# A post-norm attention and expert layer: x turned a slot sooner with its bound multiplied on GpSimd, a second slot in new order, and the last pairs' products, norms and outputs in later tiles

## The chip, the cores and the metric

One core of a Trainium2 chip. The time is that of one execution on the device in microseconds; the median of three runs counts.

## The reference

One layer on x of shape (4, 512, 128): causal attention with 16 heads of 64, a residual and a layer norm, then a mixture of 8 experts of which each token takes 2, again with a residual and a layer norm.

```python
q = jnp.einsum('qdh,bcd->bhcq', Q, x) * sq
k = jnp.einsum('qdh,bcd->bhcq', K, x) * sq
v = jnp.einsum('vdh,bcd->bhcv', V, x) * sv
att = jnp.einsum('bhcq,bhCq->bhcC', q, k) / d_query
p = jax.nn.softmax(jnp.where(causal, att, -jnp.inf), axis=-1)
y = jnp.einsum('bhcC,bhCv->bhcv', p, v)
z = jnp.einsum('dvh,bhcv->bcd', W, y) * (math.sqrt(d_embed / d_value) / num_heads)
x = _layernorm(x + z)
# experts: probs = softmax(x @ Wg), the two largest, weighted to a sum of 1 (combine)
h = jax.nn.relu(jnp.einsum('nd,edf->enf', x, W1))
out = jnp.einsum('ne,end->nd', combine, jnp.einsum('enf,efd->end', h, W2))
x = _layernorm(x + out)
```

## The kernel before

Each engine has its own program, written out by hand in `post_ln_layer`, and they are tied by semaphores alone. Two lists in common fix the order: `slot_uses(s)` for the 32 slots of attention (4 batches times 8 pairs of heads) and `tile_uses(i)` for the 64 tiles of the experts (4 batches times 16 tiles of 128 hidden columns). Each entry is one use of a PSUM bank, such as `("x", b)` (x of batch b turned by TensorE), `("q", n)`, `("k", n)` and `("v", u)` (projections), `("b", i)` (a value bound), `("y", n)` (the pair's result turned), `("z", b)`, `("t", b)`, `("l", b)`, `("c", b)` (a batch's attention output, its norm turned, its gate logits, its gate weights) and `("o", b)` (the expert output turned). `BANKS` gives each use its bank; all uses of a bank follow each other, each waiting for the eviction of the last. Most of them alternate between the two halves of `ps_m`.

Operands are split in a high and a low part, and products run in three passes. ACT evicts the high part of a bank (`high`, L614) and VectorE the low part after it (`low`, L811; L792 for v).

**A slot s.** TensorE makes the scores of pair s in three pieces (L1087, L1092), and in between projects q and k of pair s + 1 and one v unit, makes the value products of pair s - 2 (`values`, L1114 to L1116), turns y of pair s - 3 and adds that pair's `z_product`. VectorE takes the maxima (L834, L839), ACT the exponentials (L625) and the high halves of p, GpSimd the low parts of p: `low_23(s - 1)` (L470, L474) and then `low_01(s)` (L461). SyncE turns p by DMA transposes into `p_t` (L355); values of a pair wait for it, and for `y_done` of the head before, since `norm` (L846, L851) must have read the one bank `ps_y`.

**The value bound.** v is scaled before it is rounded to 16 bits. For that VectorE takes the largest magnitude of x per row (`x_tops`, L814) and of V per half (`v_tops`, L818), and multiplies them (`bounds`, L824, two operands in SBUF); TensorE sums over rows with a matmul against ones (L1051) and VectorE makes `v_size` and `v_scale`. Batches 1 to 3 are turned in `MIDDLE` at slots 5, 13 and 21 and bounded in the same slot (`BOUND_IN`). x of batches 2 and 3 is loaded by SyncE behind the transposes of slot 10 and 18 (L403), when the residual of two batches before has been read.

**The tiles.** Tile i: TensorE makes `up(i)`, the uses of the tile, and `down(i - 3)`. ACT and VectorE evict the hidden tile (L730, L967). For each expert VectorE multiplies the product by the gate row `c_row` (`scale_out`, L904, at every second tile from 4 on) and GpSimd adds it up (`sum_out`, L517). The gate rows are made per batch: logits, the two largest, `gates_a` to `gates_c` on GpSimd, a turn on TensorE (L1173), and a DMA to DRAM, from which SyncE spreads each row over all partitions (`load_c`, L385). It does so after the transposes of the last pair. The last three pairs' values, y turns and z products run in the first tiles, beside the experts. GpSimd makes the inverse root (`root`) and the norms (`normalise`, L532).

Of the kernel before, what the change touches and what calls it, by code (L numbers as in the profile page):

```python
# [14 lines left out]
P = 128  # L15
# [7 lines left out]
def post_ln_layer(nc, x, Q, K, V, W, Wg, W1, W2, out):  # L23
# [90 lines left out]
    for i in range(B * FT):  # L114
# [8 lines left out]
                ("K", 1): "z", ("W", 0): "z", ("W", 1): "z"}  # L123
# [34 lines left out]
    with ExitStack() as ctx:  # L158
# [122 lines left out]
        def bound_place(i):  # L281
            b, halves = bound_of(i)
            return ps_y[:, QT * VW + halves.start:QT * VW + halves.stop]
# [14 lines left out]
        top_step, scale_done = sem("top_step"), sem("scale_done")  # L298
# [20 lines left out]

        def bound_made(i):  # L320
            return 3 + 2 * i
# [15 lines left out]
        with nc.Block() as block:  # L337
# [90 lines left out]
            def _(pool):  # L428
# [28 lines left out]

                def low_01(n):
# [101 lines left out]
                for g in range(EXPERTS):  # L560
                    b, e = g // E, g % E
                    late = 1 if b == 0 else 0
                    if g == E + 1:
                        root(B - 1)
                    if g in (E + 2, E + 3):
                        normalise(B - 1, (2 * (g - E - 2), 2 * (g - E - 2) + 1))
# [10 lines left out]
                    early = 2 if b + 1 == B else 0  # L577
                    if b >= 1 and e == 5 - early:
                        root(B + b - 1)
                    if b >= 1 and e in (6 - early, 7 - early):  # L580
                        normalise(B + b - 1, (2 * (e + early - 6), 2 * (e + early - 6) + 1))
# [4 lines left out]
            def _(act):  # L586
# [101 lines left out]
                for s in range(NP):  # L688
# [19 lines left out]
                    if s < 2:  # L708
                        for use in AFTER_K[s]:
                            high(use)  # L710
                    exps(s, 2)
                    if s == 2:
                        for use in AFTER_K[s]:
                            high(use)
                    high_2(s)
                    for use in late_uses(s):
# [569 lines left out]
```

## Time and profile before

| | us |
|---|---|
| median of 3 runs (lowest, highest) | 440.63 (436.11, 441.99) |
| the profiled execution | 437.08 |
| its span | 435.2 |
| TensorE busy | 401.6 (92%) |
| VectorE busy | 334.5 (77%) |
| GpSimd busy | 301.7 (69%) |
| ACT busy | 291.1 (67%) |

Mean granted clock of TensorE 0.966. Attention ends and the tiles begin at about 310 us; the last matmul ends at 427.6. In the views PE is TensorE, DVE VectorE, POOL GpSimd, SP SyncE. Idle time is put in brackets behind the instruction that ended it, with the releaser.

### The profile page before, as it was taken

The numbers are of one execution on the slowest core, as the hardware profiler recorded it, in microseconds if no ns is written. First come the engines' busy times: TensorE is split into PE (matmuls) and PEld (weight loads), VectorE is DVE, ScalarE is ACT, GpSimd is POOL, SyncE is SP. The second block draws the span as 40 slices with busy tenths as digits, with TensorE's granted clock in tenths as the row PEclk, the third lists the DMA queues.
The fourth block names the chain that finished last, engine by engine and source line by source line (L and its number), as shares of the span: only waits on it lengthen the run. The fifth ranks groups of instructions, "written<-read, shape, count | busy, mean of one in ns | idle before, by whom it ended". The sixth has DMA issues, their size and how long they took to land. (4 is left out here: it accounts for less than half of the span.)

```text
span 435.2 us, 11512 instructions
## 1 busy us (share of the span) xinstructions
PE 401.6 (92%) x4308; PEld 308.4 (71%) x4308; DVE 334.5 (77%) x754; ACT 291.1 (67%) x554; POOL 301.7 (69%) x290
## 2 busy tenths in 40 slices
PE   7987997999999799999899999999797997999992
PEld 7765775777777577777577777778475785887881
DVE  1687777788888798888869888888836677687774
ACT  3497785888888488888758798889742443534440
POOL 2167574788767479997838997889993446838582
PEclk9999898999999899999969999999989999999997
DMA  7239766669998689997937988899895122232421
GB/s 178 65 57 154 148 128 124 117 128 169 153 168 146 120 122 170 173 172 152 192 71 143 171 159 162 158 189 162 179 167 162 50 82 75 90 107 84 112 73 49
DMA packets 178710, 57.43 MB, mean 132 GB/s; under 512 B 167040, under 2 KB 174208, under 8 KB 178464
## 3 DMA queue, kind: packets, MB, share of 16 engines
q1 hardware_dynamic: 178512, 56.12, 67.1%
q10 hardware_dynamic: 144, 0.59, 0.6%
q8 instruction: 35, 0.57, 0.5%
q14 instruction: 19, 0.16, 0.1%
HBM read 13.64 MB, written 1.11 MB: 34 GB/s over the span
## 5 line engine op out<-in xcount | busy, mean ns | idle before, releaser
L625 ACT ACTIVATE p<-ps_s,top 128x128 f32<-128x128 f32 (+3 forms) x256 | 117.5, 532 | 38.0 <-DVE top L839 37.8
L474 POOL TENSOR_TENSOR ph<-p,ph 128x896 f16<-128x896 f32 x64 | 121.4, 1897 | 24.9 <-ACT ph L640 20.0
L834 DVE TENSOR_REDUCE top_raw<-ps_s 128x2 f32<-128x256 f32 (+3 forms) x128 | 102.0, 818 | 32.2 <-PE ps_s L1092 32.1
L1087 PE MATMUL ps_s<-kt,qt 64*128 64x128 f32 (+3 forms) x768 | 92.3, 353 | 1.3 <-ACT p L625 0.7
L1087 PEld LDWEIGHTS ps_s<-kt,qt 64*128 64x128 f32 x768 | 58.4, 189 | 29.2 <-issue 11.6
L730 ACT ACTIVATE qt<-ps_s 128x512 fp32r<-128x512 f32 x64 | 38.2, 598 | 58.3 <-PE ps_s L334 58.1
L1114 PE MATMUL ps_y<-v,p_t 128*128 128x66 f16 x640 | 67.1, 197 | 5.7 <-DMA p_t<-ph 3.0
L1114 PEld LDWEIGHTS ps_y<-v,p_t 128*128 128x128 f16 x640 | 58.5, 99 | 17.7 <-issue 11.4
L1115 PE MATMUL ps_y<-v,p_t 128*128 128x64 f16 x640 | 66.5, 195 | 0.0
L1116 PE MATMUL ps_y<-v,p_t 128*128 128x66 f16 x640 | 66.4, 196 | 0.0
L470 POOL CAST ph<-p 128x512 f16<-128x512 f32 x64 | 39.0, 610 | 38.4 <-ACT p L625 38.4
L967 DVE SCALAR_TENSOR_TENSOR kt<-ps_s,qt 128x512 fp32r<-128x512 f32 x64 | 44.1, 689 | 24.2 <-ACT qt L730 21.8
L461 POOL TENSOR_TENSOR ph<-p,ph 128x768 f16<-128x768 f32 x32 | 52.9, 1653 | 12.1 <-ACT ph L635 12.1
L517 POOL TENSOR_TENSOR acc<-acc,part_out 128x512 f32<-128x512 f32 x27 | 34.8, 1290 | 35.9 <-DVE part_out L904 35.6
L1116 PEld LDWEIGHTS ps_y<-v,p_t 128*128 128x128 f16 x640 | 59.5, 99 | 0.0
L1115 PEld LDWEIGHTS ps_y<-v,p_t 128*128 128x128 f16 x640 | 59.5, 100 | 0.0
L334 PE MATMUL ps_s<-xh,w 128*128 128x512 f32 x192 | 55.3, 396 | 0.0
L334 PEld LDWEIGHTS ps_s<-xh,w 128*128 128x128 f32 x192 | 35.8, 188 | 8.5 <-POOL xh L484 0.3
L1092 PE MATMUL ps_s<-half_b 64*128 64x64 bf16 (+1 forms) x512 | 33.8, 210 | 0.0
L334 PE MATMUL ps_m<-xt,wk 128*128 128x512 f32 x96 | 31.6, 438 | 1.3 <-DVE v L792 1.3
L851 DVE SCALAR_TENSOR_TENSOR y<-ps_y,v_size,r_sum 128x256 f32<-128x256 f32 x64 | 31.0, 484 | 2.3
L334 PE MATMUL ps_m<-xt,wq 128*128 128x512 f32 x96 | 31.6, 438 | 0.0
(155 smaller groups left out, 763.6 us busy)
## 6 DMA issues: line engine op xcount, KB each, us to landing
c_row<-c_rows SPq DMA_DIRECT2D x32, 256.0 KB, 3.2
x_nat<-in_L_attn_x_dram SPq DMA_DIRECT2D x4, 256.0 KB, 3.4
p_t<-ph SPq DMA_TRANSPOSE x64, 5.1
w_raw<-in_L_ffn_W_dram SPq DMA_DIRECT2D x8, 128.0 KB, 2.8
out_dram<-x SPq DMA_DIRECT2D x3, 256.0 KB, 3.6
q_raw<-in_L_attn_Q_dram ACTq DMA_DIRECT2D x1, 512.0 KB, 5.8
k_raw<-in_L_attn_K_dram SPq DMA_DIRECT2D x1, 512.0 KB, 7.7
v_raw<-in_L_attn_V_dram SPq DMA_DIRECT2D x1, 512.0 KB, 5.1
```

Source lines behind the costliest of these rows:

```text
L334: last = nc.tensor.matmul(dst, w_parts[a], m_parts[b], start=start and k == 0, stop=stop and k == 2)
L461: pool.tensor_tensor(ph[:, n % 2, :, 1, cols], p[:, n % 2, :, cols], ph[:, n % 2, :, 0, cols], ALU.subtract).then_inc(lo_01, 1)
L470: pool.tensor_copy(ph[:, n % 2, h, 0, last], p[:, n % 2, h, last]).then_inc(hi_3, 1)
L474: pool.tensor_tensor(ph[:, n % 2, h, 1, cols], p[:, n % 2, h, cols], ph[:, n % 2, h, 0, cols], ALU.subtract).then_inc(lo_23, 1)
L625: nc.scalar.activation(p[:, n % 2, h, Q_AT[q]:Q_AT[q] + w], ps_s[:, (3 * n + k) % 2, h, S_AT[q]:S_AT[q] + w], ACT.Exp, bias=top[:, n % 2, ...
L730: nc.scalar.activation(hid_hi[i % HID_RING], up_bank[i % UP_RING], ACT.Relu).then_inc(hid_hi_done, 1)
L834: nc.vector.tensor_reduce(top_raw[:, n % 2, q, :, 0], ps_s[:, (3 * n + k) % 2, :, S_AT[q]:S_AT[q] + w], AX.X, ALU.max, negate=True).then_i ...
L967: nc.vector.scalar_tensor_tensor(out=hid_lo[i % HID_RING], in0=up_bank[i % UP_RING], scalar=0.0, in1=hid_hi[i % HID_RING], op0=ALU.max, op ...
L1087: nc.tensor.matmul(banks[h][:, S_AT[q]:S_AT[q] + w], qt[rows[h], n % 2, a, q * P:w], kt[rows[h], n % 2, c, 0:w], start=i == 0, stop=False)
L1114: nc.tensor.matmul(o1, hi, v1[b % 2][:, j, head, :], start=j == 0, stop=False)
L1115: nc.tensor.matmul(o, hi, v2[b % 2][:, j, head, :], start=False, stop=False)
L1116: ins = nc.tensor.matmul(o1, lo, v1[b % 2][:, j, head, :], start=False, stop=j == q)
```

## The change

- x of batches 1, 2 and 3 is turned in slots 4, 12 and 20 instead of 5, 13 and 21. `x_tops` follows at the end of these slots on VectorE, and `bounds` moves to GpSimd, at the start of the slot in which TensorE uses it (5, 13, 21), ahead of `low_23`.
- Slots 0 to 3: v1 and v3 are evicted by ACT ahead of the last exponentials of their slots. The bound of V's second half, its top and W's first half move from slot 1 and 2 behind the last scores of slot 2; the bounds of batch 0 move from bank y to bank z. W's second half moves to slot 3.
- Tiles: values of pair 30 at tiles 3 and 5 (1 and 2 before), of pair 31 at 10 and 12 (8 and 9); y turns at 8 and 15 (7 and 12); z products at 10 and 17 (9 and 14); z of the last batch turned at 21 (17), with its spreads, moments, root and norm one to three tiles or steps later. The output of batch 0 is turned at tile 29 (25); those of 1 and 2 keep their places.

```diff
-    MIDDLE = {b * HP - 3: [("x", b)] for b in range(1, B)}
-    AFTER_K = {0: [("Q", 1), ("K", 1)], 1: [("V", 1), ("W", 0)], 2: [("v", 4), ("W", 1)]}
-    BOUND_IN = {2: 1, HP - 3: 2, 2 * HP - 3: 3, 3 * HP - 3: 4}
+    MIDDLE = {3: [("W", 1)], HP - 4: [("x", 1)], 2 * HP - 4: [("x", 2)], 3 * HP - 4: [("x", 3)]}
+    AFTER_K = {0: [("Q", 1), ("K", 1)], 1: [("V", 1)], 2: [("b", 1), ("v", 4), ("W", 0)]}
+    BOUND_IN = {HP - 3: 2, 2 * HP - 3: 3, 3 * HP - 3: 4}
+    OUT_AT = {1: 13, 2: 9, 3: 5}
-        uses = {0: [("y", NP - 3)], 2: [("c", 0)], 7: [("y", NP - 2)], 12: [("y", NP - 1)],
-                FT + 1: [("z", B - 1)]}.get(i, [])
+        uses = {0: [("y", NP - 3)], 2: [("c", 0)], 8: [("y", NP - 2)], 15: [("y", NP - 1)],
+                FT + 5: [("z", B - 1)]}.get(i, [])
-        if b >= 1 and f == (9 if b + 1 < B else 5):
+        if b >= 1 and f == OUT_AT[b]:
+    VALUES_AT = {3: (NP - 2, 0), 5: (NP - 2, 1), 10: (NP - 1, 0), 12: (NP - 1, 1)}
-                ("K", 1): "z", ("W", 0): "z", ("W", 1): "z"}
+                ("K", 1): "z", ("W", 0): "z", ("b", 0): "z", ("b", 1): "z"}
...
# GpSimd
+                def bounds(i):
+                    b, halves = bound_of(i)
+                    pool.wait_ge(top_done, tops_of(i))
+                    pool.tensor_scalar(v_bound[:, b, halves], v_top[:, halves], V_TOP, x_top[:, b:b + 1], ALU.mult,
+                                       ALU.mult).then_inc(bound_done, 1)
+                bounds(0)
                 for s in range(NP):
+                    if s in BOUND_IN:
+                        bounds(BOUND_IN[s])
...
+                    if s == 2:
+                        bounds(1)
...
-                    if g == E + 1:
-                        root(B - 1)
-                    if g in (E + 2, E + 3):
-                        normalise(B - 1, (2 * (g - E - 2), 2 * (g - E - 2) + 1))
+                    if g == E + 2:
+                        root(B - 1)
+                    if g in (E + 3, E + 4):
+                        normalise(B - 1, (2 * (g - E - 3), 2 * (g - E - 3) + 1))
...
# ACT
-                        for use in AFTER_K[s]:
+                        for use in AFTER_K[s] + late_uses(s):
                             high(use)
...
# VectorE
                     for use in MIDDLE.get(s, []):
                         low(use)
-                        x_tops(use[1])
-                        bounds(BOUND_IN[s])
                     maxima(s, 1)
+                    if s == 2:
+                        v_tops(1)
...
+                    if s + 1 in BOUND_IN:
+                        x_tops(BOUND_IN[s + 1] - 1)
...
-                    if i in (1, 2):
-                        norm(NP - 2, i - 1)
-                    if i in (8, 9):
-                        norm(NP - 1, i - 8)
+                    if i in VALUES_AT:
+                        norm(*VALUES_AT[i])
...
# TensorE
-                    pe.wait_ge(top_step, bound_made(i))
+                    pe.wait_ge(bound_done, i + 1)
...
-                    if i in (2, 9, 14):
-                        z_product({2: NP - 3, 9: NP - 2, 14: NP - 1}[i])
+                    if i in (2, 10, 17):
+                        z_product({2: NP - 3, 10: NP - 2, 17: NP - 1}[i])
```

## Rows read from the trace of the kernel before

**Rows 1.** What TensorE waited for: us in total, times, longest us

```profile
PE ps_y L1051 <- issue: 6.7, 3, 2.3
...
PE ps_y L1114 <- DVE y L851: 2.8, 2, 1.9
PE ps_m L334 <- DVE v L792: 2.5, 2, 1.3
```

**Rows 2.** Windows of 5 us: busy us (instructions) per engine, granted clock, DMA

```profile
70.00:75.00 5.00, 4.38 (x41) 2.96 (x42) 3.04 (x7) 1.63 (x3) 0.51 (x1) 0.66 0.84 157
...
220.00:225.00 5.00, 5.00 (x46) 3.97 (x46) 2.58 (x6) 2.33 (x5) 0.61 (x1) 0.57 0.31 58
...
365.00:370.00 5.00, 2.18 (x13) 1.48 (x12) 2.75 (x7) 1.26 (x3) 3.75 (x8) 1.00 0.19 54
```

**Rows 3.** Timeline of slot 5, three engines: start us, length us, instruction [idle before]

```profile
66.40 0.66 PE L1061 MATMUL ps_m<-ident,x_nat 128*128 128x128 f32 x4 [0.18 <-DVE v L792]
...
68.33 0.68 DVE L814 TENSOR_REDUCE x_top<-xt 128x1 f32<-128x512 f32 x1
69.16 1.36 DVE L824 SCALAR_TENSOR_TENSOR v_bound<-v_top,x_top 128x2 f32<-128x2 f32 x1 [0.15 <-DVE x_top L814]
...
68.87 1.64 POOL L461 TENSOR_TENSOR ph<-p,ph 128x768 f16<-128x768 f32 x1
```

**Rows 4.** Timeline of VectorE: first maximum of slots 4, 5, 6, 12, 14, 20, 22

```profile
55.98 1.02 DVE L834 TENSOR_REDUCE top_raw<-ps_s 128x2 f32<-128x256 f32 x2 [0.96 <-PE ps_s L1092]
...
64.46 1.02 DVE L834 TENSOR_REDUCE top_raw<-ps_s 128x2 f32<-128x256 f32 x2 [0.95 <-PE ps_s L1092]
...
77.91 1.02 DVE L834 TENSOR_REDUCE top_raw<-ps_s 128x2 f32<-128x256 f32 x2 [0.94 <-PE ps_s L1092]
...
129.59 1.02 DVE L834 TENSOR_REDUCE top_raw<-ps_s 128x2 f32<-128x256 f32 x2 [0.93 <-PE ps_s L1092]
...
151.62 1.02 DVE L834 TENSOR_REDUCE top_raw<-ps_s 128x2 f32<-128x256 f32 x2 [1.96 <-PE ps_s L1092]
...
203.31 1.02 DVE L834 TENSOR_REDUCE top_raw<-ps_s 128x2 f32<-128x256 f32 x2 [0.93 <-PE ps_s L1092]
...
226.59 1.02 DVE L834 TENSOR_REDUCE top_raw<-ps_s 128x2 f32<-128x256 f32 x2 [2.04 <-PE ps_s L1092]
```

**Rows 5.** Groups of GpSimd by line and shape: count | busy us, mean ns | idle

```profile
L474 POOL TENSOR_TENSOR ph<-p,ph 128x896 f16<-128x896 f32 x64 | 121.4, 1897 | 24.9 <-ACT ph L640 20.0
...
L493 POOL TENSOR_SCALAR gate<-gate 128x4 f32<-128x4 f32 x4 | 0.9, 234 | 0.4
```

**Rows 6.** SyncE's copies of x2, x3: issue times, then KB, us to landing

```profile
129.00 0.58 SPq L403 DMA_DIRECT2D x_nat<-in_L_attn_x_dram  x1
...
x_nat<-in_L_attn_x_dram SPq DMA_DIRECT2D x1, 256.0 KB, 3.2
...
202.82 0.58 SPq L403 DMA_DIRECT2D x_nat<-in_L_attn_x_dram  x1
...
x_nat<-in_L_attn_x_dram SPq DMA_DIRECT2D x1, 256.0 KB, 3.6
```

**Rows 7.** Timeline of the first tiles: SyncE, VectorE and TensorE

```profile
309.80 13.77 SPq L355 DMA_TRANSPOSE p_t<-ph  x4
...
325.65 4.44 SPq L385 DMA_DIRECT2D c_row<-c_rows  x5
...
329.05 0.69 DVE L904 TENSOR_TENSOR acc<-ps_s,c_row 128x512 f32<-128x512 f32 x1 [3.12 <-DMA c_row<-c_rows]
...
315.10 0.20 PE L1114 MATMUL ps_y<-v,p_t 128*128 128x66 f16 x1 [2.53 <-DMA p_t<-ph]
...
330.49 0.33 PE L1124 MATMUL ps_m<-ident,y 128*128 128x128 f32 x1 [1.93 <-DVE logit L785]
```

**Rows 8.** Timeline of tiles 25 to 27: VectorE and TensorE

```profile
367.25 0.69 DVE L773 TENSOR_TENSOR res<-ps_m,x 128x512 f32<-128x512 f32 x1 [2.46 <-POOL x L532]
...
369.30 0.49 PE L1173 MATMUL ps_y<-ident,comb 128*8 128x128 f32 x3 [2.82 <-POOL comb L508]
```

More of the change, by code:

```diff
@@ L282, in bound_place @@
             b, halves = bound_of(i)
+            if b == 0:
+                return ps_z[:, halves]
             return ps_y[:, QT * VW + halves.start:QT * VW + halves.stop]
@@ L316, in wait_apart, with tops_of @@
             eng.sem_inc(wait_carrier, 1)
-        def bound_made(i):
-            return 3 + 2 * i
+        def tops_of(i):
+            return i + 2
         def bound_of(i):
@@ L576, in _ @@
                         x_low(b + 1)
[L577 to L581, printed above, removed]
+                    if g == E + 2:
+                        root(B - 1)
+                    if g in (E + 3, E + 4):
+                        normalise(B - 1, (2 * (g - E - 3), 2 * (g - E - 3) + 1))
+                    for done in range(1, B):
+                        first = done * E + OUT_AT[done] // 2 + 1
+                        if g == first:
+                            root(B + done - 1)
+                        if g in (first + 1, first + 2):
+                            normalise(B + done - 1, (2 * (g - first - 1), 2 * (g - first - 1) + 1))
                     sum_out(g)
@@ L712, in _ @@
                     if s == 2:
-                        for use in AFTER_K[s]:
+                        for use in AFTER_K[s][1:]:
                             high(use)
@@ L716, in _ @@
                     for use in late_uses(s):
+                        if s < 2:
+                            continue
                         if use[0] == "v":
@@ L742, in _ @@
                         split_w({0: 5, 2: 6, 5: 7}[i])
-                    if i == 15:
+                    if i == FT + 3:
                         take_col(B - 1)
@@ L814, in x_tops @@
                     nc.vector.tensor_reduce(x_top[:, b:b + 1], xt[:, b, 0, :], AX.X, ALU.max,
-                                            apply_absolute_value=True).then_inc(top_step, 1)
+                                            apply_absolute_value=True).then_inc(top_done, 1)
                 def v_tops(half):
                     nc.vector.tensor_reduce(v_top[:, half:half + 1], wv[:, 0, half * BANK:(half + 1) * BANK], AX.X,
-                                            ALU.max, apply_absolute_value=True).then_inc(top_step, 1)
-                def bounds(i):
-                    b, halves = bound_of(i)
-                    wait_apart(dve, top_step, bound_made(i) - 1)
-                    nc.vector.scalar_tensor_tensor(out=v_bound[:, b, halves], in0=v_top[:, halves], scalar=V_TOP,
-                                                   in1=x_top[:, b:b + 1].to_broadcast([P, halves.stop - halves.start]),
-                                                   op0=ALU.mult, op1=ALU.mult).then_inc(top_step, 1)
+                                            ALU.max, apply_absolute_value=True).then_inc(top_done, 1)
                 def maxima(n, k):
@@ L911, in _ @@
                 v_tops(0)
-                bounds(0)
                 for s in range(NP):
@@ L951, in _ @@
                         low(use)
-                        if use == ("V", 1):
-                            v_tops(1)
-                            bounds(1)
                     if s >= 2:
@@ L990, in _ @@
                         invert(b + 1)
-                    if i == FT + 3:
+                    if i == FT + 6:
                         spreads(B - 1)
+                    if i == FT + 7:
                         moments(B - 1)
-                    if b >= 1 and f == (11 if b + 1 < B else 7):
-                        spreads(B + b - 1)
-                    if b >= 1 and f == (13 if b + 1 < B else 9):
-                        moments(B + b - 1)
+                    for done in range(1, B):
+                        if i == done * FT + OUT_AT[done] + 2:
+                            spreads(B + done - 1)
+                        if i == done * FT + OUT_AT[done] + 4:
+                            moments(B + done - 1)
                 scale_out(EXPERTS - 2)
@@ L1129, in z_product @@
                     pe.wait_ge(m_low, low_at(("y", n)))
-                    if n == 0:
-                        pe.wait_ge(m_low, low_at(("W", 1)))
+                    if c in (0, 4) and n < HP:
+                        pe.wait_ge(m_low, low_at(("W", c // 4)))
                     elif c == 0:
@@ L1247, in _ @@
                         give(use)
-                    if i in (1, 2):
-                        values(NP - 2, i - 1)
-                    if i in (8, 9):
-                        values(NP - 1, i - 8)
-                    if i in (2, 9, 14):
-                        z_product({2: NP - 3, 9: NP - 2, 14: NP - 1}[i])
+                    if i in VALUES_AT:
+                        values(*VALUES_AT[i])
+                    if i in (2, 10, 17):
+                        z_product({2: NP - 3, 10: NP - 2, 17: NP - 1}[i])
                     if i >= LAG:
```

4 lines of the change are left out of this document (2 added, 2 removed).

## The prediction

> **What bounds the kernel now.** I read the page's first part first: TensorE has by far the largest busy share (the table above). Its queue is the path, so only the places where it stands still, or runs at the lower clock, are worth anything. The view of what TensorE waited for names these places [rows 1]; the windows of 5 us show the granted clock beside them [rows 2]; the timeline shows who is late.
>
> Three waits stand in front of L1051, the matmul of the value bound in slots 5, 13 and 21: 6.7 us in all [rows 1]. In slot 5 x is turned at 66.40, its top is done at 69.01, and then a VectorE multiplication of 128x2 takes 1.36 us, until 70.52, when GpSimd's L461 ends as well (70.51) [rows 3]. TensorE stood still from about 68.5. Right behind it the clock falls: 0.66 over 70 to 75 [rows 2], as 3.4 us at 1.2 GHz and the rest at 2.4 GHz give it; that costs a TensorE with work up to 1.7 us.
>
> What such a place costs in all is read from the start of one slot to that of another (VectorE's first maximum) [rows 4]. A plain slot takes 64.46 - 55.98 = 8.48. Slots 4 and 5 take 77.91 - 55.98 = 21.93, slots 12 and 13 22.03, slots 20 and 21 23.28, where two plain slots would take 16.96.
>
> **The change, part by part.**
>
> *x a slot earlier, the bound on GpSimd (slots 4/5, 12/13, 20/21).* The same instructions are issued; only the multiplication changes engine. Top and bound are now made between the two slots, some 3 us before L1051, so that wait goes, and the fall of the clock with it. What stays is the x turn, 0.58 (from 66.40 to the next scores, a little under the 0.66 of its row [rows 3]), and about 0.22 for L1051, estimated at full clock. New: x waits for the bank of the last v unit, as it does now, 0.18 [rows 3], say 0.2. VectorE takes on x's low part and its top, the top 0.68 [rows 3] and the low part as much, 1.36 in a slot where it has 0.95 free [rows 4] and which grows by 0.8 to 1; it fits in sum, but k's low part, on which the next scores wait, comes later, and I put 0.3 on the path. ACT's 0.6 for x goes into gaps of over 1 us. Slots 4 and 5 then take 16.96 + 0.58 + 0.22 + 0.2 + 0.3 = 18.26: gain 3.7. Bounds: 4.0 with VectorE hidden, 2.6 with the whole 1.36 on the path.
>
> On GpSimd the bound waits for the top, with low_23 of the last pair queued behind it: about 1.3 us later than now. The bound itself is small (a 128x4 tensor_scalar there takes 0.23), but low_23's subtraction is long, 1.90 [rows 5], and SyncE's transposes wait for it, and the values a slot later for those. Counted along the timeline p_t still lands some 1.3 us ahead of its use, so I put nothing. Without that cover it is up to 1.3 per place.
>
> *x2 and x3 come late.* SyncE's copies of x2 and x3 into x_nat are not moved: issued at 129.00 and 202.82, landed 3.2 and 3.6 later, at 132.2 and 206.4 [rows 6]. The x turn would want them 1.94 into slots 12 and 20 (66.40 less 64.46), at 131.53 and 205.25 [rows 3, 4]. So TensorE waits 0.7 and 1.2, with ACT, VectorE and the next scores in order behind it. Bounds: 0, if later slack takes it up, and 1.5 each, with VectorE's delay paid too. I take 0.75 and 1.3. Slots 12 and 13: 18.26 + 0.75 = 19.0, gain 3.0. Slots 20 and 21: 18.26 + 1.3 = 19.56, gain 23.28 - 19.56 = 3.7.
>
> *Slots 0 to 3.* V1's top, its bound and W0's low part leave VectorE's way to pair 2, and v1 and v3 are evicted ahead of the last exponentials of their slots. That takes most of the two waits on v (2.5) and of the longer wait on y (1.9) [rows 1], together 4.4. New waits, estimated by counting along the timeline: the bound of half 1 now stands on TensorE between the two value products of pair 0, and on GpSimd behind pair 1's two subtractions of 1.90 [rows 5], 1.2; W0, in the same bank, waits for the bound's eviction, which is queued on VectorE behind norm(0, 0), 0.55; W1 in slot 3, 0.3. Net 4.4 - 2.05 = 2.35. Bounds: 0.5, if the clock falls there too, and 4.4.
>
> *Last pairs in later tiles.* Now TensorE waits 2.53 for p_t of pair 30 at 315.10 [rows 7]. In tiles 3 and 5 the values find it landed, and c0, z(29), t1 and up and down products go ahead; c0 reaches ACT some 5 us sooner, counted along the timeline. But SyncE is taken by four transposes until 323.57 (309.80 + 13.77), so the first c_row is issued at 323.6 instead of 325.65 and lands 2.05 sooner, at 327.0 instead of 329.05 [rows 7]. scale_out(0) keeps its tile, 4, and VectorE stands there, with low_hidden(5), norm(30, 1) and y30's low part queued behind it, and TensorE's down(4) and up(8) behind those. So TensorE waits about 3 us in one place instead of 2.53 and 1.93 in two [rows 7]. What went ahead is given back but for c_row's 2.05 and about one product of a tile, 0.7: I take 2.75. Bounds: 1.0, with the clock falling in the 3 us, and 4.4.
>
> *z3 in tile 21, output 0 in tile 29.* c2 waits 2.82, as the add of output 0 on VectorE waits 2.46 for GpSimd's norm and invert(2) stands behind that add [rows 8]. In the new order the gates stand ahead of both. Gain 2.7; the clock stayed full there (1.00 over 365 to 370 [rows 2]), so nothing comes on top. Bounds: 1.5, with gates_c(2) held up behind root(3) on GpSimd, and 2.82. GpSimd's norm of output 0 moves three steps later, and SyncE's store of it with it, ahead of load_c(20); that row is needed over three tiles later, so 0. The other tiles, and the tail, run on TensorE as before.
>
> **Sum.** 3.7 + 3.0 + 3.7 + 2.35 + 2.75 + 2.7 = 18.2. The profiled execution took 437.08 (its span 435.2 and 1.9 around it): 418.9. It lies 0.8% under the median of the runs, 440.63 (436.11 to 441.99); the same share off the median gives 422.3. The runs above 440 likely had more falls of the clock at just the waits that go, so I take 420 for the median.
>
> **Rivals.**
> - *The clock falls at the new waits*: in slot 2 (1.2 + 0.55), in slots 12 and 20, in the 3 us at tile 8. For: at 70 it fell after some 2.2 us [rows 2, 3]. Against: 2.82 at 369.30 drew no fall [rows 2, 8]. Four falls of 1.7: 420 + 6.8, about 427.
> - *x2 and x3 land in time*, as the copies run without anything in their way: 2 less, 418. For: their issue follows a transpose that itself takes time on the queue. Against: 3.2 and 3.6 are what both took [rows 6], behind the same transposes as in the new order. By the Trainium skill's page DMA: Bandwidth & Descriptors, section Anatomy of one DMA, a copy takes about 2.0 us and its bytes over 436 GB/s (given there for GpSimd's path): an estimated 2.6 us for 256 KB. By that most of the two waits would go; the rows speak against it.
> - *The bound is still waited for*, the change not doing what it says: GpSimd reaches it only behind L461 of its pair, where VectorE's multiplication ended too [rows 3]. Then what slots 4/5, 12/13 and 20/21 gain, 10.4, is lost: about 430.5, near the edge of what can be told from no change. Against: in its program the bound stands ahead of low_23, some 3 us before its use.
> - *Slower*: the low clock feeds itself. Behind slot 21's wait it stood at 0.57 over 220 to 225 [rows 2], two falls on end, as work at 1.2 GHz ran late into further waits. Each 3.4 us costs up to 1.7; 11 more such stretches eat the 18.2, and 16 make it slower by over 2%. Against: away from long waits the windows stand at full clock.
>
> **How the numbers follow.** Forecast 0.62, its own range 416 to 424; the clock at the new waits 0.18; x in time 0.09; the bound still waited for 0.08; slower 0.03. The range 415 to 428 takes in the first three, 0.89 by these chances; what is left of doubt in their sizes brings it to 0.8. A measurement of this kernel can tell about 2%: here under 431.8, or over 449.4. The first three cases are faster, and the fourth nearly a draw: faster 0.89, the same 0.08, slower 0.03.
>
> **What would show it.** Right: no wait at L1051 in slots 5, 13 and 21 and no fall of the clock behind them; 18 to 18.5 us from the start of slot 4 to that of slot 6; waits of about 1 us at the x turn in slots 12 and 20, put down to x_nat's copy; a VectorE wait of about 7 us for c_row in tile 4, and one of TensorE of 3 us behind it; no wait at c2. Wrong: a wait of over 1.5 us in slots 4, 12 or 20, values waiting for p_t since low_23 is late, or more stretches at 1.2 GHz than before.

## The result and the profile after

The changed kernel takes 420.89 us in the median of four runs (419.64 to 421.85); the kernel before, run beside it, 438.37 (434.67 to 441.99). The ratio is 0.968, 95% interval 0.963 to 0.974. The ratios, here and below, leave out the runs that took over 1.5% more than the fastest of their kernel, so they are not the quotients of the medians. The profiled execution took 421.58, its span 419.8, against 437.08 and 435.2 before: 15.4 us less span.

What TensorE waited for in the changed kernel (us in total, times, longest):

```profile
PE ps_s L341 <- issue: 2.7, 1, 2.7
...
PE ps_m L1074 <- DMA x_nat<-in_L_attn_x_dram: 1.4, 1, 1.4
PE ps_m L1186 <- POOL comb L522: 1.4, 2, 1.0
PE ps_z L1064 <- POOL v_bound L469: 1.2, 1, 1.2
...
PE ps_m L1074 <- DVE qt L833: 0.7, 1, 0.7
PE ps_z L1078 <- DVE v_size L822: 0.4, 1, 0.4
```

The 6.7 us in front of the bound's matmul [rows 1] are gone; the 1.2 left at L1064 belong to the second bound, in slot 2. New are the two at the x turn (L1074) and the 2.7 in front of tile 8. These are the places, in the timeline of the changed kernel, TensorE first, then VectorE and SyncE:

```profile
39.39 0.35 PE L1064 MATMUL ps_z<-v_bound,ones 128*128 128x1 f32 x2 [1.20 <-POOL v_bound L469]
40.93 0.66 PE L1078 MATMUL ps_z<-ident,wo_h 128*128 128x128 f32 x4 [0.38 <-DVE v_size L822]
...
127.05 0.63 PE L1074 MATMUL ps_m<-ident,x_nat 128*128 128x128 f32 x4 [0.69 <-DVE qt L833]
...
198.84 0.63 PE L1074 MATMUL ps_m<-ident,x_nat 128*128 128x128 f32 x4 [1.40 <-DMA x_nat<-in_L_attn_x_dram]
...
316.26 0.47 PE L341 MATMUL ps_s<-qt,w 128*128 128x512 f32 x1 [2.68 <-issue]
...
353.40 0.60 PE L1186 MATMUL ps_m<-ident,comb 128*8 128x128 f32 x4 [1.02 <-POOL comb L522]
...
315.47 0.69 DVE L919 TENSOR_TENSOR acc<-ps_s,c_row 128x512 f32<-128x512 f32 x1 [6.44 <-DMA c_row<-c_rows]
...
296.94 14.94 SPq L362 DMA_TRANSPOSE p_t<-ph  x4
...
311.98 9.86 SPq L392 DMA_DIRECT2D c_row<-c_rows  x7
```

The last row of TensorE stood at 2.82 before, the one of VectorE at 3.12 [rows 7, 8].

VectorE's first maximum of slots 4, 6, 12, 14, 20, 22 and 31, which answers to [rows 4]:

```profile
53.96 1.02 DVE L849 TENSOR_REDUCE top_raw<-ps_s 128x2 f32<-128x256 f32 x2 [0.93 <-PE ps_s L1105]
...
72.53 1.02 DVE L849 TENSOR_REDUCE top_raw<-ps_s 128x2 f32<-128x256 f32 x2 [0.94 <-PE ps_s L1105]
...
124.58 1.02 DVE L849 TENSOR_REDUCE top_raw<-ps_s 128x2 f32<-128x256 f32 x2 [0.93 <-PE ps_s L1105]
...
143.65 1.02 DVE L849 TENSOR_REDUCE top_raw<-ps_s 128x2 f32<-128x256 f32 x2 [0.94 <-PE ps_s L1105]
...
195.66 1.02 DVE L849 TENSOR_REDUCE top_raw<-ps_s 128x2 f32<-128x256 f32 x2 [0.93 <-PE ps_s L1105]
...
215.43 1.02 DVE L849 TENSOR_REDUCE top_raw<-ps_s 128x2 f32<-128x256 f32 x2 [0.94 <-PE ps_s L1105]
...
293.11 1.02 DVE L849 TENSOR_REDUCE top_raw<-ps_s 128x2 f32<-128x256 f32 x2 [0.70 <-PE ps_s L1105]
```

Slots 4 and 5 take 72.53 - 53.96 = 18.57 instead of 21.93, slots 12 and 13 take 19.07 instead of 22.03, slots 20 and 21 take 19.77 instead of 23.28. From the start of slot 31 to the end it is 419.8 - 293.11 = 126.69; before, where slot 31 started at 304.39, 130.81. So 11.3 of the 15.4 were gained ahead of the last slot, and 4.1 behind it.

How much of it is the clock? The windows of 5 us show it (per engine busy us and instructions, then granted clock, DMA share, GB/s). The kernel before, windows below full clock beside those of [rows 2]:

```profile
40.00:45.00 5.00, 3.10 (x39) 2.62 (x38) 3.52 (x7) 3.65 (x7) 2.25 (x2) 0.84 1.12 189
45.00:50.00 5.00, 5.00 (x66) 3.64 (x64) 3.44 (x9) 2.54 (x7) 4.35 (x3) 0.82 0.37 70
...
145.00:150.00 5.00, 5.00 (x48) 3.71 (x47) 3.68 (x10) 3.05 (x6) 0.61 (x1) 0.66 0.58 110
215.00:220.00 5.00, 2.72 (x15) 1.74 (x13) 4.61 (x8) 2.28 (x5) 2.95 (x2) 0.75 1.09 207
...
315.00:320.00 5.00, 4.48 (x66) 3.37 (x67) 1.58 (x4) 1.11 (x2) 4.68 (x5) 0.66 1.10 207
```

The changed kernel, its only two between the start-up and the tail:

```profile
315.00:320.00 5.00, 3.74 (x13) 3.02 (x14) 4.37 (x17) 1.19 (x2) 0.77 (x1) 0.70 0.52 180
320.00:325.00 5.00, 5.00 (x48) 4.07 (x47) 4.10 (x13) 1.40 (x3) 3.41 (x5) 0.95 0.37 105
```

One minus the clock, times 5 us, summed over these windows and the two of [rows 2] (70 and 220): 10.2 us of full clock lost before, 1.75 after. So up to 8.5 of the 15.4 us is work that now runs at 2.4 instead of 1.2 GHz; it is an upper bound, as TensorE does not work all the time in such a window. TensorE's busy time brings it closer: the same 4308 matmuls kept it busy for 401.6 us before and for 396.8 after. By that 4.8 of the 15.4 us are the clock's, and the other 10.6 are waits that went.

### The profile page after: what moved, and what is told of

Read it like the earlier page. It is cut to its first block, busy times and chain, and to the rows that moved or that the text cites. A ratio compares the mean times of both kernels' runs of the same rounds, so it can differ in the third digit from the quotient of the medians.

```text
span 419.8 us, 11508 instructions
## 1 busy us (share of the span) xinstructions
PE 396.8 (95%) x4308; PEld 304.0 (72%) x4308; DVE 329.5 (78%) x749; ACT 290.3 (69%) x554; POOL 303.1 (72%) x295
## 4 chain that ended last, share of the span: by engine, by line
PE 49%; POOL 20%; DVE 10%; issue 8%; DMA 6%; ACT 5%; SPq 1%; POOLq 0%; DVEq 0%; ACTq 0%
PE ps_s L341 14%; PE ps_m L341 12%; POOL ph L488 9%; PE ps_s L1100 8%; DVE top_raw L849 5%; DMA p_t<-ph 3%; POOL ph L475 3%; POOL ph L484 3%; PE ps_z L341 3%; ACT p L645 3%; PE ps_y L1127 2%; PE ps_m L1137 2%; PE ps_y L1129 2%; PE ps_y L1128 2%; DMA k_raw<-in_L_attn_K_dram 2%
## 5 line engine op out<-in xcount | busy, mean ns | idle before, releaser
L488 POOL TENSOR_TENSOR ph<-p,ph 128x896 f16<-128x896 f32 x64 | 121.5, 1899 | 23.6 <-ACT ph L660 18.2
L1100 PE MATMUL ps_s<-kt,qt 64*128 64x128 f32 (+3 forms) x768 | 90.0, 347 | 2.0 <-ACT p L645 1.1
L1100 PEld LDWEIGHTS ps_s<-kt,qt 64*128 64x128 f32 x768 | 57.2, 185 | 29.2 <-issue 12.4
L1127 PEld LDWEIGHTS ps_y<-v,p_t 128*128 128x128 f16 x640 | 57.2, 97 | 10.9 <-issue 8.0
L1127 PE MATMUL ps_y<-v,p_t 128*128 128x66 f16 x640 | 64.8, 195 | 0.2 <-DMA p_t<-ph 0.2
L1128 PE MATMUL ps_y<-v,p_t 128*128 128x64 f16 x640 | 64.2, 192 | 0.0
L1129 PE MATMUL ps_y<-v,p_t 128*128 128x66 f16 x640 | 64.0, 193 | 0.0
L531 POOL TENSOR_TENSOR acc<-acc,part_out 128x512 f32<-128x512 f32 x27 | 34.9, 1293 | 33.5 <-DVE part_out L919 33.5
L475 POOL TENSOR_TENSOR ph<-p,ph 128x768 f16<-128x768 f32 x32 | 52.9, 1654 | 7.7 <-ACT ph L655 7.5
L1129 PEld LDWEIGHTS ps_y<-v,p_t 128*128 128x128 f16 x640 | 58.1, 97 | 0.0
L1128 PEld LDWEIGHTS ps_y<-v,p_t 128*128 128x128 f16 x640 | 58.1, 98 | 0.0
L341 PE MATMUL ps_m<-xt,wk 128*128 128x512 f32 x96 | 30.7, 428 | 0.2 <-DVE v L814 0.2
```

Source lines behind the costliest of these rows:

```text
L341: last = nc.tensor.matmul(dst, w_parts[a], m_parts[b], start=start and k == 0, stop=stop and k == 2)
L475: pool.tensor_tensor(ph[:, n % 2, :, 1, cols], p[:, n % 2, :, cols], ph[:, n % 2, :, 0, cols], ALU.subtract).then_inc(lo_01, 1)
L488: pool.tensor_tensor(ph[:, n % 2, h, 1, cols], p[:, n % 2, h, cols], ph[:, n % 2, h, 0, cols], ALU.subtract).then_inc(lo_23, 1)
L1100: nc.tensor.matmul(banks[h][:, S_AT[q]:S_AT[q] + w], qt[rows[h], n % 2, a, q * P:w], kt[rows[h], n % 2, c, 0:w], start=i == 0, stop=False)
L1127: nc.tensor.matmul(o1, hi, v1[b % 2][:, j, head, :], start=j == 0, stop=False)
L1128: nc.tensor.matmul(o, hi, v2[b % 2][:, j, head, :], start=False, stop=False)
```

## The experiments

Every run starts from the changed kernel; its diff shows the lines that matter, with ... where lines are left out. The expectations call a batch a sequence; c2 is the turn of the gate weights of batch 2 on TensorE. Lengths come from the first maxima of the slots, as above, in each run's profile; the last column of lengths is from the start of slot 31 to the end of the span. The ratio is to the kernel before, run on the same chip at the same time; its interval reaches 0.5 to 1.5% to either side, while the lengths of plain slots move by 0.02 us, so the lengths carry the readings. Each length is that of one execution, with the falls of the clock that this one met.

| run | slots 0-3 | 4, 5 | 6 | 12, 13 | 15 | 20, 21 | from 31 | median us | ratio, interval |
|---|---|---|---|---|---|---|---|---|---|
| before | 39.18 | 21.93 | 8.49 | 22.03 | 8.47 | 23.28 | 130.81 | 438.37 | |
| changed | 37.42 | 18.57 | 8.87 | 19.07 | 8.79 | 19.77 | 126.69 | 420.89 | 0.968 (0.963-0.974) |
| u_x | 37.42 | 20.40 | 8.50 | 22.04 | 8.46 | 23.45 | 125.92 | 432.19 | 0.996 (0.989-1.003) |
| x_old_pool | 37.44 | 19.27 | 8.50 | 19.29 | 8.78 | 19.30 | 125.29 | 420.86 | 0.966 (0.958-0.974) |
| x_dve | 37.43 | 18.56 | 8.49 | 19.11 | 8.47 | 19.76 | 127.34 | 421.87 | 0.968 (0.961-0.976) |
| x_buffers | 37.45 | 18.58 | 8.87 | 18.69 | 8.78 | 18.70 | 126.66 | 419.45 | 0.963 (0.953-0.972) |
| b_inside | 37.42 | 18.57 | 8.48 | 19.16 | 8.70 | 21.85 | 125.31 | 420.75 | 0.964 (0.957-0.971) |
| u_slots03 | 39.17 | 18.57 | 9.26 | 19.36 | 8.46 | 19.96 | 127.00 | 424.21 | 0.979 (0.965-0.993) |
| u_tiles | 37.44 | 18.56 | 8.90 | 19.24 | 8.84 | 21.72 | 130.29 | 426.18 | 0.980 (0.965-0.994) |
| u_tiles_c2 | 38.98 | 18.55 | 8.92 | 19.17 | 8.87 | 21.73 | 134.76 | 430.81 | 0.990 (0.977-1.002) |
| c_first | 37.42 | 18.55 | 8.96 | 19.10 | 8.97 | 21.73 | 123.24 | 419.10 | 0.962 (0.957-0.968) |
| root_late | 37.41 | 18.55 | 8.90 | 19.04 | 8.72 | 19.76 | 127.79 | 422.05 | 0.970 (0.964-0.976) |
| best | 37.42 | 18.60 | 8.47 | 18.69 | 8.47 | 18.66 | 127.09 | 418.11 | 0.959 (0.953-0.965) |
| three | 37.43 | 18.57 | 8.49 | 18.69 | 8.47 | 18.66 | 124.93 | 416.20 | 0.951 (0.944-0.958) |

### The x part undone

```diff
-    MIDDLE = {3: [("W", 1)], HP - 4: [("x", 1)], ...}
+    MIDDLE = {3: [("W", 1)], HP - 3: [("x", 1)], ...}
...
                     for use in MIDDLE.get(s, []):   # VectorE
                         low(use)
+                        if use[0] == "x":
+                            x_tops(use[1])
+                            bounds(BOUND_IN[s])
...
```

> The changed kernel, with its x part alone undone: x of sequences 1 to 3 turned in slots 5, 13 and 21 again, its top and the bound's multiplication on VectorE right behind it. By the theory that this part brings what the slots show (3.36, 2.96 and 3.51 us in the three pairs of slots, less 0.7 given back in slots 6 and 15), the time goes from 420.9 to about 430, with waits of over 2 us before the bound's matmul and a fall of the clock behind at least one. By the rival that the waits before the bound came from late work of slots 0 to 3, and that those slots being shorter already took most of them away, it stays under 425.

Measured: 432.19, with 439.59 for the kernel before beside it; the ratio, 0.996 (0.989 to 1.003), does not tell the two apart. The waits at the bound are back (2.16, 2.28 and 2.28), and slots 12 and 13, 20 and 21 are as long as before. Slots 4 and 5 are 1.53 shorter than before with the same wait: behind it the clock stayed full this time. The waits in these two slots add up to 2.34 in both, and TensorE's busy time is 19.59 before and 18.06 here, so that much is the price of one fall of the clock. The x part carries the larger share of the change: 11.3 us by the medians, and 7.8 of 15.4 by the slots in the table, where the profiled execution of this run was the fastest of its ten.

### Slot and engine apart

The x part is two edits: x a slot sooner, and the multiplication on GpSimd. One run keeps the old slot and moves the engine alone:

```diff
-    MIDDLE = {3: [("W", 1)], HP - 4: [("x", 1)], ...}
+    MIDDLE = {3: [("W", 1)], HP - 3: [("x", 1)], ...}
...
                         low_23(s - 1, 1)            # GpSimd
-                    if s == 2:
-                        bounds(1)
+                    if s == 2 or s in BOUND_IN:
+                        bounds(BOUND_IN.get(s, 1))
...
```

> The changed kernel, with x in slots 5, 13 and 21 again and the bound's multiplication on GpSimd there, behind the two low parts of the pair before. By the theory that the slot does the work, the waits before the bound's matmul are back, over 1.8 us each, and the time is that of the run with the whole x part undone, 432. By the rival that VectorE's slow multiplication was the wait, they fall to under 1 us each, no fall of the clock follows, and the time is about 424.

The other keeps the new slot and leaves the multiplication on VectorE:

```diff
...
                     if s + 1 in BOUND_IN:           # VectorE
                         x_tops(BOUND_IN[s + 1] - 1)
+                        bounds(BOUND_IN[s + 1])
```

> The changed kernel, with x in its new slots 4, 12 and 20, but the bound's multiplication on VectorE right behind x's top, as before, instead of on GpSimd. By the theory that the slot does the work and the engine does not, no wait before the bound's matmul and a time within 1 us of 420.9, perhaps a little less, as the low part on GpSimd no longer queues behind the bound (slots 6 and 15 at 8.5 instead of 8.87 and 8.79). By the rival that the move to GpSimd is needed, the multiplication takes its 1.36 us beside GpSimd's subtraction, the next maxima stand behind it, and three places cost about 1 us each: 424.

Measured: 420.86 and 421.87; either edit alone gives the whole time of both. The first run went against the theory that the slot decides: in the old slot the wait shrinks to about 1 us, no fall of the clock follows, and the time is better still than its rival had it (in its profile the clock also stayed full behind the wait in front of tile 8, so that 1.4 of it lie behind the start of slot 31). The second went against the rival that the move to GpSimd is needed. The rows say why. VectorE and GpSimd in slot 5 of the run with the x part undone:

```profile
67.34 1.36 DVE L844 SCALAR_TENSOR_TENSOR v_bound<-v_top,x_top 128x2 f32<-128x2 f32 x1 [0.15 <-DVE x_top L834]
...
67.05 1.64 POOL L475 TENSOR_TENSOR ph<-p,ph 128x768 f16<-128x768 f32 x1
```

The same multiplication in the new slot, between two instructions of GpSimd:

```profile
63.33 0.16 DVE L844 SCALAR_TENSOR_TENSOR v_bound<-v_top,x_top 128x2 f32<-128x2 f32 x1 [0.15 <-DVE x_top L834]
...
62.16 0.61 POOL L484 CAST ph<-p 128x512 f16<-128x512 f32 x1 [2.12 <-ACT p L643]
63.49 1.90 POOL L488 TENSOR_TENSOR ph<-p,ph 128x896 f16<-128x896 f32 x1 [0.72 <-ACT ph L658]
```

And in the old slot on GpSimd, where it takes its turn in the queue, ahead of L475, and TensorE waits half as long:

```profile
66.12 0.27 POOL L469 TENSOR_SCALAR v_bound<-v_top,x_top 128x2 f32<-128x2 f32 x1 [0.20 <-DVE x_top L834]
66.47 1.66 POOL L475 TENSOR_TENSOR ph<-p,ph 128x768 f16<-128x768 f32 x1
...
66.48 0.35 PE L1062 MATMUL ps_y<-v_bound,ones 128*128 128x2 f32 x2 [1.01 <-issue]
```

A multiplication of two numbers a partition costs 0.16 us alone and 1.36 beside L475; it ends when that ends (68.70 and 68.69). The Trainium skill, page SBUF — State Buffer, section SBUF: two separate sides, has a rule for it: VectorE and GpSimd share a pair of ports, which the instruction that starts first holds to its end, and a VectorE instruction with two inputs in SBUF is shut out by a GpSimd instruction that reads SBUF. These rows agree: L475 had started 0.29 sooner.

The two edits overlap, and together they gain nothing more. Against the old slot with GpSimd, the new slot makes slots 4 and 5 shorter by 0.7, as the last 1 us of wait goes. Over all three places it gives as much back in slots 12 and 20, where x comes late, and in slot 6.

### x of sequences 2 and 3 loaded sooner

```diff
+        x_in = [x_nat[:, b, :, :] if b < 2 else x1[:, b, :, :] for b in range(B)]
...
-                    if s in (HP + 3, 2 * HP + 3):
+                    if s in (HP + 1, 2 * HP + 1):
                         b = s // HP + 1
-                        sp.wait_ge(m_low, low_at(("z", b - 2)))
-                        sp.dma_start(x_nat[:, b % 2, :, :], x_tiles[b])...
+                        sp.dma_start(x_in[b], x_tiles[b])...
...
```

> The changed kernel, with x of sequences 2 and 3 loaded two slots sooner, into a place of their own (those of the normalised x1, which is written later), so that no copy is under way when x is turned. By the theory that the copy's landing is what TensorE waits for in both slots, 0.69 and 1.41 fall to about 0.2 each: slots 12 and 20 at 9.58 like slot 4, 1.7 us less, 419.2, and the low clock that followed the wait of slot 20 in other runs is gone. By the rival that the wait of slot 12 is the low part of q on VectorE, as the row names it, only slot 20 gets shorter, by 1.2.

Measured: slots 12 and 13 at 18.69, slots 20 and 21 at 18.70, 1.45 less together, and 419.45. TensorE at the x turn of slot 12, the only wait left there:

```profile
125.51 0.66 PE L1074 MATMUL ps_m<-ident,x 128*128 128x128 f32 x4 [0.16 <-DVE v L814]
```

So the 0.69 in the changed kernel was the copy, which went out at 124.04 and landed 2.9 later, though its row names q's low part on VectorE. That ended at about the same time, but x does not wait for it: here x is turned at 125.51, while q's low part runs from 125.37 to 126.05. The rival fell.

### The bound inside the low part

```diff
...
-                def low_23(n, h):                   # GpSimd
+                def low_23(n, h, i=None):
                     ... tensor_copy ...
+                    if i is not None:
+                        bounds(i)
                     ... tensor_tensor subtract ...
...
-                        low_23(s - 1, 0)
-                        low_23(s - 1, 1)
+                        low_23(s - 1, 0, BOUND_IN.get(s))
+                        low_23(s - 1, 1, 1 if s == 2 else None)
```

> The changed kernel, with GpSimd's multiplication of each bound put inside the low part beside it, between its copy and its subtraction, instead of ahead of the copy (slots 5, 13, 21) or behind both parts (slot 2). By the theory that the bound held up the low part, its transposes and so ScalarE's next high part two slots later, slots 6 and 15 fall from 8.87 and 8.79 to about 8.5, and the wait of 1.21 before the second bound's matmul in slot 2 falls under 0.4: 1.6 less in all, 419.3. By the rival that those two slots are long for another reason and that the wait in slot 2 moves to the turn of W0 or to the values of pair 1, 420.5 or more.

Measured: 420.75, by a mixed result; in this run x3 also came later, and slots 20 and 21 took 2.08 more, which hides part of the gain. Slot 6 falls to 8.48. What held it in the changed kernel is seen on GpSimd at the start of slot 5, and on ScalarE in slot 6:

```profile
63.28 0.27 POOL L469 TENSOR_SCALAR v_bound<-v_top,x_top 128x2 f32<-128x2 f32 x1 [3.23 <-DVE x_top L836]
63.67 0.61 POOL L484 CAST ph<-p 128x512 f16<-128x512 f32 x1
...
76.17 0.84 ACT L655 ACTIVATE ph<-p 128x768 f16<-128x768 f32 x1 [0.90 <-DMA p_t<-ph]
```

The copy of the last pair's low part stands behind the bound (in the run with VectorE's bound it started at 62.16), so the transposes of that pair come later, and two slots on ScalarE waits 0.90 for the buffer that they read (with VectorE's bound the same instruction started at 75.37, without a wait); y and k come late behind it. In the table slot 6 is 8.87 or more in every run in which the bound stands ahead of that copy, and 8.47 to 8.50 in every other. Slot 15 fell only to 8.70; it is 8.46 or 8.47 in all four runs with the bound on VectorE, and longer in eight of nine with it on GpSimd. ScalarE waits for the same buffer there, 0.31 in the changed kernel and 0.24 here, and not at all where the slot is 8.46 or 8.47; what of GpSimd's work makes the transposes late there stays open.

In slot 2 the rival held. The bound's wait went, but the turn of W0 waited instead. In a later kernel (below) that was freed too, and the values of pair 0 waited. TensorE in slot 2 of these two runs, this one first:

```profile
39.71 0.66 PE L1076 MATMUL ps_z<-ident,wo_h 128*128 128x128 f32 x4 [1.77 <-DVE v_size L820]
```

```profile
40.24 0.19 PE L1138 MATMUL ps_y<-v,p_t 128*128 128x66 f16 x1 [1.71 <-DVE y L873]
```

1.20 + 0.38, 1.77 and 1.71: slot 2 takes 11.60 each time. What ends last there is VectorE's y of pair 0, behind the last maxima of the slot: it ends at 40.81 in the changed kernel, at 39.59 and at 40.09 in these two, and TensorE goes on 0.12 to 0.15 later. In the third the eviction of the second bound, taken ahead of these maxima, itself makes y 0.4 later within the slot.

### Slots 0 to 3 undone

```diff
-    AFTER_K = {0: [("Q", 1), ("K", 1)], 1: [("V", 1)], 2: [("b", 1), ("v", 4), ("W", 0)]}
+    AFTER_K = {0: [("Q", 1), ("K", 1)], 1: [("V", 1), ("W", 0)], 2: [("v", 4), ("W", 1)]}
...
-                        for use in AFTER_K[s] + late_uses(s):   # ScalarE
+                        for use in AFTER_K[s]:
...
```

> The changed kernel, with its slots 0 to 3 alone as before: W0 in slot 1, W1 and the second bound in slot 2, their bounds multiplied on VectorE, v1 and v3 evicted behind the last exponentials. By the theory that the 2.0 us by which the changed kernel leads at the start of slot 4 are this part's whole worth, about 423. By the rival that later slack takes them up, 421 as the changed kernel; by the rival that the new waits in slot 2 cost as much as the old ones, 421 too, but then with slot 4 starting no later than in the changed kernel.

Measured: 424.21, slots 0 to 3 at 39.17, as before; 1.75 is the part's worth. The first theory holds, but not all of it is waits. The old order has a fall of the clock in both its profiles (0.84 and 0.82 over 40 to 50, above; 0.75 and 0.91 in this run), the new order in one of twelve: in the second run of the next section, where these slots took 38.98 (0.66 over 40 to 45). Over slots 0 to 3 TensorE is busy for 34.4 us in the old order, 33.9 in the new, and 35.3 in the new with the fall; it waits 4.7, 3.5 and 3.7. So some 1.3 of the 1.75 are waits and 0.5 the clock. The old order without a fall was not seen, and why the new one drew it so seldom was not tried.

### The tiles undone, in two steps

The first run puts the last pairs' values and y back, the second the last z and the outputs too:

```diff
...
-    VALUES_AT = {3: (NP - 2, 0), 5: (NP - 2, 1), 10: (NP - 1, 0), 12: (NP - 1, 1)}
+    VALUES_AT = {1: (NP - 2, 0), 2: (NP - 2, 1), 8: (NP - 1, 0), 9: (NP - 1, 1)}
...
-    OUT_AT = {1: 13, 2: 9, 3: 5}      # second run only
+    OUT_AT = {1: 9, 2: 9, 3: 5}
-                FT + 5: [("z", B - 1)]
+                FT + 1: [("z", B - 1)]
...
```

> The changed kernel, with the values of the last two pairs in tiles 1, 2, 8 and 9 again and y of them in tiles 7 and 12; the last sequence's z and the outputs stay in their later tiles. By the theory that these later tiles are worth what the tiles gained (4.1) less what the shorter wait at c2 gave (1.8), about 423. By the rival that the new wait of 2.7 us in tile 8 and the low clock behind it eat what they bring, 421 or less.

> The changed kernel, with the whole tile part undone: values, y, the last sequence's z and the outputs in the tiles of before. By the theory that the tile part is worth 4.1 us, about 425, with a wait of 2.8 us before the transposes of the third sequence's gates again, and 1.8 us over the run that undoes the pairs' tiles alone. By the rival that the wait at c2 goes for another reason (the tiles come at other times than before), the two runs agree within 0.5.

Measured: from the start of slot 31 on 130.29 and 134.76, against 126.69. Both runs also met a longer wait at x in slot 20 (2.11 instead of 1.40), with a fall of the clock behind it, together 1.95, which has nothing to do with tiles. So the pairs' tiles are worth 3.6, more than the 2.3 read from the traces, and all of it is wait, as TensorE's busy time behind the start of slot 31 is the same within 0.2 (113.1 and 113.3). The wait at c2 goes from 1.03 to 2.82 as the theory has it. But 1.8 of wait does not make 4.5. The rest is the clock: TensorE is busy for 116.2 in the second run. Its windows:

```profile
40.00:45.00 5.00, 4.61 (x42) 3.75 (x41) 3.35 (x10) 3.17 (x5) 3.09 (x3) 0.66 0.91 174
...
320.00:325.00 5.00, 2.71 (x9) 2.32 (x10) 4.02 (x11) 0.60 (x1) 0.99 (x1) 0.62 0.72 209
325.00:330.00 5.00, 4.37 (x39) 3.17 (x37) 2.63 (x13) 1.19 (x3) 2.21 (x4) 0.69 0.15 50
...
365.00:370.00 5.00, 5.00 (x17) 3.93 (x16) 2.17 (x7) 1.63 (x3) 2.73 (x3) 0.66 0.17 56
```

It fell behind the 2.82 at c2, where the kernel before, with the same 2.82, kept it at 1.00 [rows 2, 8], and twice around 325. The tiles of before and of this run stand in the same order and take 130.81 and 134.76, with TensorE busy for 113.1 and 116.2.

### The rows of c ahead of the last transposes

```diff
                 turn(NP - 1, 0)                     # SyncE
+                load_c(0)
+                load_c(1)
                 turn(NP - 1, 1)
-                for g in range(4):
+                for g in range(2, 4):
                     load_c(g)
```

> The changed kernel, with the loads of the first two rows of c issued on SyncE ahead of the last of the four transposes instead of behind it. By the theory that the row came late because SyncE stood in transposes until 311.9 (ScalarE's store of the rows had gone out at 307.05), the first row is issued about 3 us sooner, VectorE's wait for it falls from 6.4 to about 3.5, TensorE's 2.7 in front of tile 8 goes, and the low clock behind it too: 3 to 4 us less, 417 to 418. By the rival that the store of the rows or the row's own landing holds it, the row is issued at most 1 us sooner and the time stays within 1 us of 420.9.

SyncE, VectorE and TensorE:

```profile
310.76 0.86 SPq L392 DMA_DIRECT2D c_row<-c_rows  x2
311.71 3.94 SPq L362 DMA_TRANSPOSE p_t<-ph  x1
...
314.35 0.69 DVE L921 TENSOR_TENSOR acc<-ps_s,c_row 128x512 f32<-128x512 f32 x1 [4.34 <-DMA c_row<-c_rows]
...
315.15 0.47 PE L341 MATMUL ps_s<-qt,w 128*128 128x512 f32 x1 [0.57 <-issue]
```

Measured: 123.24 from the start of slot 31 on, 3.45 less; the wait in front of tile 8 is 0.57, and the clock stays full there. The theory holds, with a smaller step: counted from the start of slot 31 the row goes out at 16.70 instead of 18.87, as SyncE now waits 1.8 for the store of the rows. The median is 419.10; in the profiled execution slots 20 and 21 took 1.96 more than in the changed kernel, as x3 came later in this run too.

### The last root later

```diff
-                    if g == E + 2:                  # GpSimd
+                    if g == E + 3:
                         root(B - 1)
```

and its normalisation one step later with it.

> The changed kernel, with the reciprocal root and the normalisation of the last x1 one expert later on GpSimd, behind the third sequence's gates instead of ahead of them. By the theory of the prediction's bound, that the gates are held up behind that root, the wait of 1.02 before the transposes of these gates falls to 0.2: 420. By the rival that the sum of the experts' parts, which comes ahead of the gates in either order, holds them, it falls to about 0.8 and no difference in the time is to be seen.

GpSimd, then TensorE:

```profile
349.58 1.30 POOL L531 TENSOR_TENSOR acc<-acc,part_out 128x512 f32<-128x512 f32 x1 [1.87 <-DVE part_out L919]
350.83 0.21 POOL L512 TENSOR_TENSOR gate<-gate 128x4 f32<-128x4 f32 x1
...
352.03 0.60 PE L1186 MATMUL ps_m<-ident,comb 128*8 128x128 f32 x4 [0.89 <-POOL comb L522]
...
361.65 0.96 PE L341 MATMUL ps_s<-xh,w 128*128 128x512 f32 x3 [0.90 <-DVE kt L980]
```

Measured: 0.89 instead of 1.02, the rival's case. The sum of an expert's part (L531) waits for VectorE and stands ahead of the gates in either order. In the changed kernel VectorE had the gates' reciprocal ready at 351.42, while GpSimd was in that sum from 350.96 to 352.25. No run took the sum out of the way. And a new wait of 0.90 comes at 361.65; the tiles take 1.1 more.

### Put together

> A version put together from the readings: x in its new slots with the bounds of sequences 1 to 3 multiplied on VectorE between the slots, x of sequences 2 and 3 loaded two slots sooner into a place of their own, the second bound made inside the low part beside it and its eviction taken ahead of the last maxima of slot 2, the first two rows of c ahead of the last transposes, the last root one expert later. If the waits add up as read (slots 6 and 15: 0.7; slots 12 and 20: 1.45; slot 2: 1.3; tile 8: 2.7 and its low clock 1; c2: 0.2), 413 to 414. By the rival that what one wait gives the next one takes back, over 418.

Measured: 418.11, the rival's case. The slots add up as read (slots 6, 15, 12 and 20: 2.2 less), slot 2 does not, and the tiles take 127.09, with 1.8 waited in front of tile 8, the 0.90 of the last root and a low clock. Without the last root and slot 2:

> The three edits that shortened something in a run of their own, together: bounds of sequences 1 to 3 multiplied on VectorE between the slots, x of sequences 2 and 3 loaded two slots sooner, the first two rows of c ahead of the last transposes; slot 2 and the last root as in the changed kernel. By the theory that the last root's new place was what cost the run before it its tiles, the tiles after the start of the last slot take the 123.2 us of the run with c's rows first, the slots the 274.4 of the run before, and the time is about 415. By the rival that the rows of c come later when the slots run faster (their store landed 3.9 us after its issue there, 2.7 with c's rows first alone), the wait in front of tile 8 stays near 1.8 and the time is 417.

Measured: 416.20, ratio 0.951 (0.944 to 0.958), the fastest here, about 1.1% under the changed kernel by the medians. The rival held for the tiles: 124.93, not 123.2. SyncE, ScalarE's queue and TensorE there:

```profile
294.23 10.85 SPq L363 DMA_TRANSPOSE p_t<-ph  x3
...
303.99 0.55 ACTq L703 DMA_DIRECT2D c_rows<-ct_rows  x1
...
307.94 0.82 SPq L393 DMA_DIRECT2D c_row<-c_rows  x2
...
312.49 0.47 PE L342 MATMUL ps_s<-qt,w 128*128 128x512 f32 x1 [1.96 <-issue]
```

SyncE, free from 294.23 + 10.85 = 305.08, sends the first row out 3.95 after the store of the rows, against 2.7 in the run with c's rows alone, having waited 2.8 for that store instead of 1.8. Why the store took longer was not tried.

## Why the prediction was right, and where it was not

The forecast was 420, the measured median 420.89. But the sum itself said 18.2 us off the profiled execution, and 15.5 came; 418.9 was 2.7 too good, and the 1.1 added for the median hid a part of that. So it is in part luck that the number came this near.

- **Bound and x (slots 4/5, 12/13, 20/21).** 18.26, 19.0 and 19.56 were forecast, 18.57, 19.07 and 19.77 measured; no wait at the bound, and no fall of the clock behind it. The reason given was half of it. The prediction put the gain on the slot, and wrote of the other edit that "only the multiplication changes engine". It had both rows that end together [rows 3] and did not ask what the multiplication costs without its neighbour: 0.16 instead of 1.36. The engine alone does as much.
- **GpSimd's low part behind the bound, put at nothing.** This step failed. It counted p_t against its use by TensorE, but the buffer that the transposes read is wanted back by ScalarE two slots later: 0.38 in slot 6. Some 0.3 more went in slot 15.
- **x2 and x3 late.** Right in place and size: 0.75 and 1.3 forecast, 0.69 and 1.40 measured, and 0.38 and 1.07 gained when the copies go sooner. By the fit of the Trainium skill (page DMA: Bandwidth & Descriptors, section Anatomy of one DMA, given there for GpSimd's path) the copies would have taken an estimated 2.6. The changed kernel's trace differs, with 2.9 and 4.1, so the rows decided rightly.
- **Slots 0 to 3.** 2.35 forecast, 1.76 measured. The new waits were sized well (1.2, 0.55 and 0.3 forecast; 1.20, 0.38 and 0.16 measured), their meaning was not: to take them away gains nothing, as VectorE's y ends last in slot 2 in any case. And the term was all waits, where the runs show some 1.3 of waits and 0.5 of a fall of the clock that the old order had and that the prediction did not see there.
- **Last pairs.** 2.75 forecast. VectorE's wait of about 7 (6.44), TensorE's of 3 (2.68) and c_row 2.05 sooner (2.3, counted from the start of slot 31) came as forecast. The traces leave 4.1 - 1.8 = 2.3 for it; undone alone, the part cost 3.6, so the parts of the tiles do not simply add up.
- **c2.** 2.7 forecast, 1.8 came: the term that was mis-sized most. That "the gates stand ahead of both" is true of the norm and of the add of output 0, but the sum of an expert's part stands ahead of the gates as well. The bound named root(3) for that; moving it took only 0.13 off the wait. That the sum is what is left of it is read from the rows, not tried.

What is missing of 18.2, by slots: 0.6 in slots 0 to 3, 0.6 in the three pairs of slots, 0.7 in slots 6 and 15, 1.3 in the tiles; 0.4 came from the start and from slots 22 to 30.

Of the rivals, the clock's happened once in the profiled execution (tile 8), as the kernel before also has one in its first tiles (0.66 over 315 to 320), and more often in other runs: behind slot 20's wait in four of them. x did not come in time, the bound was not waited for, and nothing got slower.

## What to carry to other kernels

When a tiny instruction takes over a microsecond and ends with its neighbour on another engine, price it without that neighbour before pricing where it stands: moving it in time or to the other engine may each be enough, and the two do not add. Removing the wait that a row names helps only if what ends next is not just as late: slot 2 kept its length through three different waits. When work is put ahead of a producer, follow its result to everyone who waits for it, also to the one who wants the buffer back.

## What the runs showed of the hardware that was not expected

- The clock does not answer to the length of a wait alone. A wait of 2.82 before the same matmul left it at 1.00 in one run and was followed by 0.66 in another; in slot 20 the four waits of 1.38 to 1.57 were followed by full clock and the four of 2.1 by a fall; but one of 2.16 before the bound, in the run with the x part undone, by full clock. In front of tile 8, 1.80 was followed by a fall in the run put together (0.73 over 310 to 315), and 2.90 by none in the run with the x part undone. One fall cost 1.5 us in slots 4 and 5 (21.93 and 20.40), and tiles in the same order took 130.8 with one fall and 134.8 with three.
- The copy of x3, 256 KB from the same place in the order, took 4.1 or 4.2 us in four runs and 4.5 in four others, and TensorE waited 1.4 to 1.6 or 2.1 for it.
